# Attention in steps of two key tiles over three score buffers, with the shift rows on another DMA queue

### What is the reference?

```python
x = x + _L0_attn_ref(_layernorm(x), ...)        # the part that the diff touches
x = x + _L0_ffn_ref(_layernorm(x), ...)         # 16 experts and a shared one
x = x + _L1_attn_ref(_layernorm(x), ...)        # linear attention
x = x + _L1_ffn_ref(_layernorm(x), ...)         # top two of eight experts

def _L0_attn_ref(query, key, value, in_proj_weight, out_proj_weight):
    qkv = jnp.einsum('bte,fe->btf', query, in_proj_weight).reshape(b, t, 3, H, D)
    ...
    scores = jnp.einsum('bhqd,bhkd->bhqk', q / math.sqrt(D), k)
    scores = jnp.where(causal[None, None], scores, -jnp.inf)
    attn = jax.nn.softmax(scores, axis=-1)
    out = jnp.einsum('bhqk,bhkd->bhqd', attn, v)
    ...
```

### What was edited?

A step is now two key tiles, 1024 columns, and the diagonal of a query block is two steps, of 1024 and 256 columns. Three PSUM buffers of two banks take turns in place of two of three banks, so that TensorE writes the scores of step u+2 once the exp of step u-1 is taken. A head has 72 steps (56 full ones, 16 on the diagonals) where it had 46 (38 and 8). The ring stays at 12 tiles. The mask is one VectorE operation for each part of the diagonal. The four copies of the shift row into the stacks are issued from ScalarE ahead of its exps, and not from SyncE.

```diff
--- before.py
+++ after.py
@@ -391,10 +391,12 @@
     return plan
 
 
-ST = 3
-RING = ST * GT
+ST = 2
+BUFS = 3
+RING = 3 * GT
 DIAG_AT = (0, GW, 2 * GW, 2 * GW - P)
 DIAG_W = 2 * GW + 2 * P
+DIAG_TILES = ((0, 1, 3), (2,))
 
 
 def bounded_plan():
@@ -412,16 +414,22 @@
 
         for qb, kt in tiles:
             if kt == GT - 1:
-                steps.append(qb)
+                steps += [(qb, 0), (qb, 1)]
                 products.append((len(steps) - 1, qb, qb))
-    steps.append(0)
+    steps += [(0, 0), (0, 1)]
     products.append((len(steps) - 1, 0, 0))
     return steps, products
 
 
 STEPS, PRODUCTS = bounded_plan()
 NB, NP = len(STEPS), len(PRODUCTS)
-assert NB % 2 == 0
+
+
+def is_diag(u):
+
+    return isinstance(STEPS[u][0], int)
+
+
 PLACE = {t: n for n, t in enumerate((qb, kt) for qb in reversed(range(QB)) for kt in range(GT * qb))}
 ENDS = [max(m for m in range(NP) if PRODUCTS[m][1] == qb) for qb in reversed(range(QB))]
 STARTS = [min(m for m in range(NP) if PRODUCTS[m][1] == qb) for qb in reversed(range(QB))]
@@ -462,8 +470,8 @@
 
 def last_use(u):
 
-    if isinstance(STEPS[u], int):
-        n = QB - 1 - STEPS[u]
+    if is_diag(u):
+        n = QB - 1 - STEPS[u][0]
         qb = QB - 1 - (n - 2) % QB
         return [m for m in range(NP) if PRODUCTS[m][1:] == (qb, qb)][0], n < 2
     tiles, _ = STEPS[u]
@@ -508,9 +516,9 @@
         shift = pool.sb("shift", [P, 2, NT], F32R)
         shiftT = pool.sb("shiftT", [2 * NT, P], F32R)
         recip = pool.sb("recip", [P, GT])
-        scores = [pool.ps(f"scores{r}", [P, ST, GW]) for r in range(2)]
-        psS = [b[:, 0:2, :] for b in scores]
-        psM = [b[:, 2, :] for b in scores]
+        scores = [pool.ps(f"scores{r}", [P, ST, GW]) for r in range(BUFS)]
+        psS = [b[:, :, :] for b in scores[0:2]]
+        psM = [scores[2][:, r, :] for r in range(2)]
         psO = [pool.ps(f"psO{r}", [P, GW]) for r in range(2)]
         flat = lambda b: b[:, :, :].rearrange("p a q -> p (a q)")
         stack_in = [pool.sem(f"stack_in{s}") for s in range(NSTK)]
@@ -534,8 +542,8 @@
         N_HEAD = sum(e[0] in "MTF" for e in PLAN)
         CLEARED = 4
         ONES = len(HALVES) * NSTK * 16
-        KEYS_AT = min(u for u in range(NB) if not isinstance(STEPS[u], int) and max(kt for _, kt in STEPS[u][0]) >= 2 * GT)
-        ROWS_AT = min(u for u in range(NB) if not isinstance(STEPS[u], int) and min(qb for qb, _ in STEPS[u][0]) < QB - 1)
+        KEYS_AT = min(u for u in range(NB) if not is_diag(u) and max(kt for _, kt in STEPS[u][0]) >= 2 * GT)
+        ROWS_AT = min(u for u in range(NB) if not is_diag(u) and min(qb for qb, _ in STEPS[u][0]) < QB - 1)
         CHAIN = 2
 
         def rolled(eng, body):
@@ -556,19 +564,26 @@
 
         def region(u):
 
-            if isinstance(STEPS[u], int):
-                return diag[(QB - 1 - STEPS[u]) % 2][:, :]
+            if is_diag(u):
+                qb, part = STEPS[u]
+                return diag[(QB - 1 - qb) % 2][:, 2 * GW * part:min(2 * GW * (part + 1), DIAG_W)]
             tiles, place = STEPS[u]
             return ring[:, place * GW:(place + len(tiles)) * GW]
 
         def bounded_scalar(act):
+            act.wait_ge(row_ok, 1)
+            for s in range(NSTK):
+                for half in HALVES:
+                    row = qs[s][half + SROWS:half + SROWS + 1, :].rearrange("o (g t) -> o g t", t=GW)
+                    nc.scalar.dma_start(row.bitcast(F32), shift_row[:, :].bitcast(F32).unsqueeze(1).to_broadcast([1, G, GW])).then_inc(rows_in, 16)
+
             def body(h, i, j, last):
                 for u in range(NB):
                     act.wait_ge(psS_ok, NB * h + u + 1)
                     m, head_before = last_use(u)
                     act.wait_ge(p_free, NP * (h + (0 if head_before else 1)) + m + 1)
                     dst = region(u)
-                    nc.scalar.activation(dst, flat(scores[u % 2])[:, 0:dst.shape[1]], ACT.Exp).then_inc(p_ok, 1)
+                    nc.scalar.activation(dst, flat(scores[(NB * h + u) % BUFS])[:, 0:dst.shape[1]], ACT.Exp).then_inc(p_ok, 1)
 
             rolled(act, body)
 
@@ -579,16 +594,10 @@
             def mask(h, u):
 
                 dve.wait_ge(p_ok, NB * h + u + 1)
-                p = region(u)
-                for part, count in ((p[:, 0:GW + P], 2), (p[:, 2 * GW - P:2 * GW + P], 2)):
-                    step = GW if part.shape[1] > 2 * P else P
-                    two = diag_view(part, step)
-                    v.tensor_tensor(two, two, tri.unsqueeze(1).to_broadcast([P, 2, P]), ALU.mult).then_inc(masked, 1)
-
-            def diag_view(part, step):
-                if step == P:
-                    return part.rearrange("p (a q) -> p a q", q=P)
-                return part.rearrange("p (a q) -> p a q", q=P)[:, ::GW // P, :]
+                qb, part = STEPS[u]
+                blocks = diag[(QB - 1 - qb) % 2][:, :].rearrange("p (a q) -> p a q", q=P)
+                two = blocks[:, 7:9, :] if part else blocks[:, 0:5:GW // P, :]
+                v.tensor_tensor(two, two, tri.unsqueeze(1).to_broadcast([P, 2, P]), ALU.mult).then_inc(masked, 1)
 
             def copy(h, n):
                 dve.wait_ge(p_free, NP + NP * h + ENDS[n] + 1)
@@ -614,7 +623,7 @@
                             divide(h, n)
                         elif n in ENDS:
                             copy(h, ENDS.index(n))
-                    if u < NB and isinstance(STEPS[u], int):
+                    if u < NB and is_diag(u):
                         mask(h, u)
 
             dve.sem_inc(o_free, 2)
@@ -632,15 +641,16 @@
                     pe.wait_ge(keys_in, ROWS)
                 if h == 0 and u == ROWS_AT:
                     pe.wait_ge(stack_in[0], ROWS)
-                if u or not isinstance(h, int) or h:
-                    pe.wait_ge(p_ok, NB * h + u - 1)
-                if isinstance(STEPS[u], int):
-                    parts = [(STEPS[u], GT * STEPS[u] + m, DIAG_AT[m], P * m) for m in range(GT)]
+                if NB * h + u >= BUFS:
+                    pe.wait_ge(p_ok, NB * h + u + 1 - BUFS)
+                if is_diag(u):
+                    qb, part = STEPS[u]
+                    parts = [(qb, GT * qb + m, DIAG_AT[m] - 2 * GW * part, P * m) for m in DIAG_TILES[part]]
                 else:
                     parts = [(qb, kt, GW * m, 0) for m, (qb, kt) in enumerate(STEPS[u][0])]
                 for qb, kt, at, q0 in parts:
                     half = HALVES[kt % 2]
-                    ins = t.matmul(flat(scores[u % 2])[:, at:at + GW - q0],
+                    ins = t.matmul(flat(scores[(NB * h + u) % BUFS])[:, at:at + GW - q0],
                                    ks[j % NSTK][half:half + SROWS + 1, kt * P:(kt + 1) * P],
                                    qs[j % NSTK][half:half + SROWS + 1, qb * GW + q0:(qb + 1) * GW], start=True, stop=True,
                                    tile_position=(half, 0))
@@ -676,10 +686,11 @@
 
             def body(h, i, j, last):
                 for u in range(1, NB + 1):
-                    if u + 1 < NB:
-                        score(h, i, j, u + 1)
+                    n = u + BUFS - 1
+                    if n < NB:
+                        score(h, i, j, n)
                     elif not last:
-                        score(h + 1, i, j + 1, u + 1 - NB)
+                        score(h + 1, i, j + 1, n - NB)
                     for kind, n in BESIDE[u]:
                         if kind == "T":
                             turn(h, n)
@@ -690,8 +701,8 @@
             pe.wait_ge(clear, CLEARED)
             pe.wait_ge(ones_in, ONES)
             pe.wait_ge(rows_in, 4 * 16)
-            score(0, 0, 0, 0)
-            score(0, 0, 0, 1)
+            for u in range(BUFS):
+                score(0, 0, 0, u)
             rolled(pe, body)
 
         def bounded_sync(sp):
@@ -700,11 +711,6 @@
                     sp.wait_ge(p_free, NP + NP * h)
                     load(sp, h + NSTK - 1, (j + NSTK - 1) % NSTK)
 
-            sp.wait_ge(row_ok, 1)
-            for s in range(NSTK):
-                for half in HALVES:
-                    row = qs[s][half + SROWS:half + SROWS + 1, :].rearrange("o (g t) -> o g t", t=GW)
-                    sp.dma_start(row.bitcast(F32), shift_row[:, :].bitcast(F32).unsqueeze(1).to_broadcast([1, G, GW])).then_inc(rows_in, 16)
             rolled(sp, body)
 
         def bounded_gpsimd(pool_eng):
```

### What did one profiled run look like?

How to read it: one execution, slowest core, us unless ns; L and a number is a source line. 1 busy time by engine, 2 the same in 40 slices (tenths; PEclk the granted TensorE clock), 3 DMA queues, 4 the chain that set the end, 5 groups by cost and what they waited for, 6 DMA issues and landing times. The chain is left out here.

```text
span 2717.5 us, 37534 instructions
## 1 busy us (share of the span) xinstructions
PE 2406.7 (89%) x15087; PEld 1353.7 (50%) x15087; DVE 1210.4 (45%) x2496; ACT 1549.7 (57%) x1783; POOL 629.7 (23%) x543
## 2 busy tenths in 40 slices
PE   8579999999999999999878667999679989938998
PEld 4323333333333333333667556888445555528997
DVE  5312222222222222222556745556377777565654
ACT  4368888888888889888332114555222222214554
POOL 0000000000000000000113435766333443433543
PEclk9879999999999999999979888999799999968999
DMA  5453333333333333330310104666300000033442
GB/s 198 151 70 47 47 48 47 48 44 42 40 43 41 41 41 40 47 48 1 130 43 24 62 8 127 154 155 148 86 1 32 16 16 32 17 103 88 110 116 43
DMA packets 107278, 176.13 MB, mean 65 GB/s; under 512 B 18776, under 2 KB 80728, under 8 KB 104024
## 3 DMA queue, kind: packets, MB, share of 16 engines
q1 hardware_dynamic: 87128, 145.67, 25.2%
q0 software_dynamic: 19968, 27.96, 5.9%
HBM read 123.96 MB, written 49.18 MB: 64 GB/s over the span
## 5 line engine op out<-in xcount | busy, mean ns | idle before, releaser
L571 ACT ACTIVATE att_ring<-att_scores 128x1536 f32<-128x1536 f32 x608 | 855.2, 1430 | 109.5 <-PE att_scores L643 102.8
L643 PE MATMUL att_scores<-att_qs,att_ks 49*128 49x512 f32 (+3 forms) x2304 | 512.3, 439 | 39.2 <-DMA att_qs<-att_shift_row 36.9
L643 PEld LDWEIGHTS att_scores<-att_qs,att_ks 49*128 49x128 f32 x2304 | 217.3, 185 | 547.2 <-issue 267.7
L667 PE MATMUL att_psO<-att_ring,att_vs 128*32 128x512 f32 x3584 | 478.3, 606 | 0.0
L595 DVE COPY att_osb<-att_psO 128x512 f32<-128x512 f32 x128 | 88.6, 692 | 490.7 <-PE att_psO L667 490.7
L732 POOL COPY att_vs<-values_vall 128x544 f32<-128x544 f32 x16 | 10.7, 667 | 1030.2 <-PE att_psO L667 1029.9
L602 DVE TENSOR_REDUCE att_sums<-att_psO 128x68 f32<-128x272 f32 x128 | 56.3, 440 | 318.9 <-PE att_psO L674 318.4
L571 ACT ACTIVATE att_diag<-att_scores 128x1280 f32<-128x1280 f32 x128 | 156.3, 1234 | 69.6 <-PE att_scores L643 68.1
L667 PEld LDWEIGHTS att_psO<-att_ring,att_vs 128*32 128x32 f32 x3584 | 70.7, 108 | 153.3 <-issue 95.8
L667 PE MATMUL att_psO<-att_diag,att_vs 128*32 128x128 f32 (+3 forms) x1024 | 144.7, 446 | 1.4 <-DVE att_diag L586 0.2
L2069 POOL TENSOR_TENSOR lin_spread<-lin_qsT,const_head 128x1024 f32<-128x1024 f32 x64 | 120.2, 1900 | 71.8 <-issue 36.5
(11 more groups left out here) (362 smaller groups left out, 3579.9 us busy)
## 6 DMA issues: line engine op xcount, KB each, us to landing
att_qs<-qparts_dram SPq DMA_DIRECT2D x90, 256.0 KB, 9.5
att_ks<-kparts_dram SPq DMA_DIRECT2D x90, 256.0 KB, 19.7
experts_w<-L_ffn_w SPq DMA_DIRECT2D x16, 1024.0 KB, 7.2
qparts_dram<-qkv_part SPq DMA_DIRECT2D x16, 512.0 KB, 4.3
kparts_dram<-qkv_part SPq DMA_DIRECT2D x16, 512.0 KB, 4.9
first_o<-L_ffn_Wg SPq DMA_DIRECT2D x16, 512.0 KB, 3.9
first_o<-L_ffn_Wu SPq DMA_DIRECT2D x16, 512.0 KB, 4.8
first_o<-L_ffn_Wd SPq DMA_DIRECT2D x16, 512.0 KB, 6.8
```

Of the source, the lines that this page charges most:

```text
L571: nc.scalar.activation(dst, flat(scores[u % 2])[:, 0:dst.shape[1]], ACT.Exp).then_inc(p_ok, 1)
L643: ins = t.matmul(flat(scores[u % 2])[:, at:at + GW - q0], ks[j % NSTK][half:half + SROWS + 1, kt * P:(kt + 1) * P], qs[j % NSTK][half:half ...
L667: ins = t.matmul(psO[n % 2][32 * c:32 * c + 32, GW - p.shape[1]:], vs[j % 2][:, GT * kg + c, :], p, start=m in STARTS and (qb > 0 or c == ...
```

### How fast was the old version?

| what | us |
| --- | --- |
| time, median of 3 | 2721.4 |
| the profiled execution, its own time | 2719.51 |
| its span | 2717.5 |
| PE / ACT / DVE / POOL busy in it | 2406.7 / 1549.7 / 1210.4 / 629.7 |
| stretch 670 to 740 us (attention): PE / ACT / DVE busy | 68.98 / 60.90 / 17.91 |
| granted TensorE clock of that stretch, share of full | 1.00 |
| stretch 116 to 153.5 us (start of attention): PE / ACT busy | 0.37 / 1.49 |

### Faster or slower?

The edit cost 1.5% of the run time.

The changed kernel takes 2764.15 us (median of 4 runs, 2763.36 to 2765.98) against 2722.83 us before (median of 4 runs, 2718.81 to 2734.55); the ratio on record is 1.0147, with a 95% interval of 1.0121 to 1.0172. It is slower by 1.5%, outside the range that was forecast.

A forecast was written before the change was run, and what follows sets the result against it. The prediction took TensorE to set the time where the change acts; the earlier start (-18 us) and +3 us summed to -15 us, giving 2706 us, range 2692 to 2724 us, with 71% for within 1%.

The forecast's parts named there:

- the steady part: Recurring score tiles and products within each head: predicted to change by 0 to +0.3 us per head, up to 5 us in all.
- on the diagonal, with its product and turn, further under: ScalarE at the diagonals: predicted to stay further under TensorE's time than in the full steps, where it is just under.
- The third buffer: One more score buffer to run ahead: predicted to win back only part of TensorE's 1.02 us idle per head.
- a fourth score tile: TensorE's scores: one more tile at most 0.24 us on top of 1.66 us, so about 1.9 us for four tiles.
- The estimate of 0.90 us for 1024 columns: ScalarE's exp of one 1024-column step, carried on from 1.35 and 1.12 us; two of them take 1.8 us.
- The way to slower that was named: Exp takes 1.03 us without overlap, ScalarE becomes the limit, 4.5 us per head, 2778 us; slower given 7%.
- The forecast of 18 to 21 us: Start of the attention: first scores begin at 132 to 136 us instead of 153.56, 18 to 21 us earlier.
- the 2 to 4 us forecast: First head: keys and queries still in flight may hold it and give back 2 to 4 us of the earlier start.

### Why was the prediction wrong?

**The main cause.** The changed kernel is 41 us slower because VectorE does its work in the order of its program, and the new schedule put the mask of the diagonal's second part behind the divide of the query block before. (The turn is TensorE's transposes of a finished block's output; the divide is VectorE's division of it by the softmax sum.) With steps of two tiles the turn and the divide of a block fall into the very step of that second part. The divide waits for TensorE's turn, the mask for the divide, TensorE's diagonal product 1.03 us for the mask, and ScalarE 1.49 us for the scores behind that product, six times a head. The earlier start won back 20 of the 58 us that the heads lost by it. With the mask put ahead of the divide, and nothing else changed, the kernel took 2651.48 us in place of 2764.15, and a head 68.08 us in place of 75.07, mostly as each of the six gaps fell from 1.49 to 0.38 us. Before the change no turn shared a step with a diagonal, so the same order of VectorE cost nothing: from the second head on no diagonal product waited for a mask.

**The step that failed** is that the steady part would grow by 0 to 0.3 us per head, ScalarE staying "on the diagonal, with its product and turn, further under" TensorE. It grew by 3.62 us, from 71.45 to 75.07, 58 us in all. The sum took each engine's work by itself; at the diagonal the limit is not work but a chain through the programs of three engines (VectorE, TensorE, ScalarE), and VectorE, busy only 17.91 us of 70, never came into it. A low share of busy time said nothing about where its next instruction stood in its queue.

**The third buffer and the cost of a tile.** The prediction let the third buffer win back no more than part of 1.02 us of TensorE's idle time a head, and priced a fourth score tile at up to 0.24 us, 1.9 us for four tiles. Both missed. Score tiles run in pairs on the two halves of the array: three take 0.66 us from their start to the product's, and four take 0.66 us as well (with the mask ahead, 622.66 to 623.32 us); with the kernel before and all its score tiles on one half, three took 0.91 us and a head 80.8 us. So TensorE, when it is behind, does four tiles and their product in 1.66 us. ScalarE needs 2 x 0.92 = 1.84 us for them and is the limit away from the diagonals (the products there start at 601.27 and 603.10 us, 1.83 us apart); the prediction had TensorE as the limit with 1.9 us. Both are under what four tiles took before, (4 x 0.66 + 3 x 1.00) / 3 = 1.88 us. Repaired, the steps of two tiles beat those of three by 71.45 - 68.08 = 3.4 us a head. The 28 groups of four tiles give 28 x 0.04 = 1.1 us of that; what gives the rest was not tried apart, but ScalarE's waits for scores fell by 8.6 - 5.6 = 3.0 us a head in all. It takes the third buffer for the gain: with two buffers of two tiles and the mask ahead the kernel took 2753.57 us and a head 74.9 us. The Trainium skill, in "TensorE: Matmul & The Clock Gate", section "Part 3: Packing small matmuls — row/col tiling", says that small matmuls placed on different rows of the array run at the same time; the trace agrees, with 0.66 us for three tiles and for four.

**The exp.** The estimate of 0.90 us for 1024 columns, once exps follow one another, was right: 0.92 us. The way to slower that was named, an exp of 1.03 us without overlap, did not come about: the kernel got slower by another way, which the prediction didn't have.

**The start.** The forecast of 18 to 21 us was right: the first scores start at 133.65 us in place of 153.56, 19.9 us earlier, held by the rows of ones. Some of it was to be given back, by keys and queries in flight. In the changed kernel the stage behind the attention starts 40.1 us later, where 16 heads at 3.62 us less the 19.9 us of the start make 38.0; the 2.1 us between them hold whatever was given back (TensorE waited 1.58 us for keys in the first head), but also a longer end, 15.3 us from the last diagonal to the next stage in place of 13.9, and aren't split further. With the shift rows alone moved in the kernel before, the first scores start 20.6 us earlier, 6.7 us of that were given back, more than the 2 to 4 us forecast, and the gain was 13.4 us. The Trainium skill, in "DMA: Bandwidth & Descriptors", section "Issuing engines are not separate DMA queues", says that issuing from several engines saves only the time of the issuing sequencer, as the transfers share the same DMA engines. Here the measurement goes beyond that: the copies, whose row was ready at 118.1 us before the change, had stood behind bulk loads in SyncE's program until 136.47 us, and went out at 118.95 us from ScalarE's, so what was saved is their place in line, 17.5 us.

### What carries over to other kernels?

Before you call an engine idle, list what stands ahead of each of its instructions in its own program: when a schedule is cut into finer steps, work that used to fall into different steps can fall into one, and the order within a step then matters. Put first what another engine's next work hangs on (here the mask), and last what only the end of a block needs (the divide). Here finer steps paid only with enough buffers to cover the long product between them: with three buffers a head took 68.1 us, with two 74.9 us, against 71.45 us for the coarse steps.

### What did the runs show of the hardware?

Of matmuls with 49 rows, by turns on rows 0 and 64 of the array, three tiles of 512 columns take as long as four, 0.66 us from the first one's start to the next product's; with all of them on rows 0 to 48, three take 0.91 us. That a group of three leaves half of a pair empty is how I read these numbers.

With all score matmuls of the kernel before on one half of the array, the granted clock stayed at half, 1.2 GHz, until about 300 us, though TensorE was busy without a gap from 180 to 284 us, and ScalarE got 9 exps done where before it did 15 in the same stretch. The stretches of that run and one of before (stretch, its length, busy time and count of PE, PEld, DVE, ACT and POOL, granted clock, DMA share, GB/s; PEld is TensorE's loading of weights):

```profile
206.00:232.00 26.00, 26.00 (x86) 9.19 (x85) 2.20 (x6) 12.61 (x9) 0.00 (x0) 0.50 0.00 1
...
284.00:310.00 26.00, 25.16 (x112) 10.33 (x109) 7.55 (x21) 11.48 (x10) 0.67 (x1) 0.67 0.34 46
310.00:336.00 26.00, 26.00 (x154) 10.52 (x150) 2.99 (x7) 22.20 (x17) 0.00 (x0) 1.00 0.62 76
```

```profile
206.00:232.00 26.00, 25.10 (x176) 9.17 (x169) 10.70 (x29) 19.45 (x15) 0.67 (x1) 1.00 0.07 13
```

The attention ended 211 us later in that run, of which 16 x 9.35 = 150 us are its longer heads. Whether such a start comes in every execution of it isn't known, as it was run once, and why the clock stayed down is open. In the kernel before and the changed one it stood at 0.99 and 0.83 in the second ten microseconds after the first scores, and with the shift rows alone moved at 0.92 in the third.
